# A new order of work on four engines in the front stage of a two-layer cross-attention kernel

## The diff under test

The projections of the keys and of the second layer's values (`turned_product` into k0 and v1) move from the start of step l into step l - 1, one between the two `hidden` products and one behind `key_values`, and go to the banks TURN and OUT. `values_and_keys` moves to the start of the step and uses banks 5 and 3. `key_features` moves behind the output product, `key_values` behind the second `hidden`. VectorE and ScalarE follow the new order. The normed query rows get a tile of their own (`r`, over `q1`) in place of `z`. GpSimd adds the two bias rows to x behind the split of the keys, where it did so ahead of it.

```diff
+        r = q1[:, :, :].rearrange("p (i h) e -> p i (h e)", i=TPG)
+        VK = (5, 3)
 # PE, one step
             def step(l, a, b):
                 if l.live:
-                    due(pe, ctx_evac, l.n + 1)
-                    due(pe, on_evac, TPG * l.n - 1)
-                    turned_product(bank(PAIR0), w0T[:, WK], ctxT, k0_mm)
-                    due(pe, on_evac, TPG * l.n - 1)
-                    turned_product(bank(PAIR0 + 1), keep["wkv"][:, :, D:2 * D], ctxT, v1_mm)
+                    for i in range(TPG):
+                        values_and_keys(l, i)
                 if a.live:
+                    if l.live:
+                        due(pe, v1_evac, KC * l.n + KC)
                     due(pe, o_made, a.n + 1)
                     turn32(bank(OUT), y, o_turned)
...
+                if a.live:
+                    due(pe, o_evac, a.n + 1)
+                    row_product(bank(OUT), yT, w0T[:, WO], wo_mm)
                 if l.live:
                     due(pe, k0_evac, KC * l.n + KC)
-                    due(pe, v1_evac, KC * l.n + KC)
+                    due(pe, y_made, TPG * l.n + TPG)
+                    turn32(bank(TURN), y, y_turned)
+                    due(pe, v0_evac, TPG * l.n + TPG)
+                    due(pe, k1_evac, TPG * l.n + TPG)
                     due(pe, on_evac, TPG * l.n)
                     for i in range(TPG):
                         key_features(l, i)
-                if a.live:
-                    due(pe, o_evac, a.n + 1)
-                    row_product(bank(OUT), yT, w0T[:, WO], wo_mm)
-                if l.live:
-                    due(pe, y_made, TPG * l.n + TPG)
-                    turn32(bank(TURN), y, y_turned)
-                    due(pe, kp_evac, TPG * l.n + TPG)
-                    values_and_keys(l, 0)
                 if b.live:
                     due(pe, r_made, TPG * b.n + TPG)
-                    turn32(bank(HIDDEN), z, r_turned)
-                if l.live:
-                    values_and_keys(l, 1)
+                    turn32(bank(HIDDEN), r, r_turned)
...
+                if follows(l):
+                    context_turned(l.n + 1)
                 if a.live:
...
                     hidden(a, 0)
-                if l.live:
-                    key_values(l, 0)
-                    key_values(l, 1)
+                if follows(l):
+                    turned_keys(l.n + 1)
                 if a.live:
                     hidden(a, 1)
                 if l.live:
+                    key_values(l, 0)
+                    key_values(l, 1)
+                if follows(l):
+                    due(pe, x1_made, a.n + 1)
+                    turned_values(l.n + 1)
+                if l.live:
                     attend(l, 0)
                     attend(l, 1)
-                if follows(l):
-                    context_turned(l.n + 1)
 # ScalarE: keys_out and values_out are the old first eight lines, reading TURN and OUT;
 # v2 and y leave ahead of the key features
+                if follows(l):
+                    context_out(l.n + 1)
                 if a.live:
                     hidden(a, 0)
+                if follows(l):
+                    keys_out(l.n + 1)
+                if a.live:
+                    hidden(a, 1)
                 if l.live:
                     key_values(l, 0)
                     key_values(l, 1)
+                if follows(l):
+                    values_out(l.n + 1)
                 if a.live:
-                    hidden(a, 1)
+                    scaled(a, 0)
                 if l.live:
                     attended(l, 0)
-                if a.live:
-                    scaled(a, 0)
-                if l.live:
                     attended(l, 1)
-                if follows(l):
-                    context_out(l.n + 1)
                 if a.live:
                     scaled(a, 1)
 # VectorE
                 if l.live:
                     moments(l.n, NORM_A, stat, aggr)
+                    due(dve, v2_made, 2 * TPG * l.n)
+                    due(dve, k3_made, l.n)
+                    for i in range(TPG):
+                        values_and_keys(l, i)
                     normed(y, l.n, NORM_A, rstd_a, y_made)
...
-                    normed(z, b.n, NORM_Q, rstd_q, r_made)
-                if l.live:
-                    values_and_keys(l, 0)
+                    due(dve, qn_made, b.n)
+                    normed(r, b.n, NORM_Q, rstd_q, r_made)
...
-                    due(dve, r_turned, b.n + 1)
                     normed(z, a.n, NORM_F, gain, z_made)
...
-                if l.live:
-                    values_and_keys(l, 1)
 # GpSimd: the two additions to x_tiles (bo, bp) move from ahead of the four passes
 # that split the keys into k3 to behind them
```

More of the change, by code:

```diff
@@ L540, in values_and_keys @@
                     for c in range(KC):
-                        last = pe.matmul(bank(PAIR1 + i)[:, n * D:n * D + D], ctxT[:, c, i * P:i * P + P],
+                        last = pe.matmul(bank(VK[i])[:, n * D:n * D + D], ctxT[:, c, i * P:i * P + P],
                                          w[:, c, :], start=(c == 0), stop=(c == KC - 1))
@@ L555, in query_features @@
             def query_features(l, c):
-                for r in range(P // QR):
-                    q = slice(QR * r, QR * r + QR)
-                    last = pe.matmul(bank(PAIR0 + r)[:, GR * c:GR * c + GR], keep["bdq"][q, P * r:P * r + P],
+                for n in range(P // QR):
+                    q = slice(QR * n, QR * n + QR)
+                    last = pe.matmul(bank(PAIR0 + n)[:, GR * c:GR * c + GR], keep["bdq"][q, P * n:P * n + P],
                                      q0T[q, c, :], start=True, stop=True)
@@ L609, in values_turned, with turned_keys, turned_values @@
                     last.then_inc(v_turned, 1)
+            def turned_keys(n):
+                due(pe, ctx_evac, n + 1)
+                turned_product(bank(TURN), w0T[:, WK], ctxT, k0_mm)
+            def turned_values(n):
+                turned_product(bank(OUT), keep["wkv"][:, :, D:2 * D], ctxT, v1_mm)
             def step(l, a, b):
                 if l.live:
-                    due(pe, ctx_evac, l.n + 1)
-                    due(pe, on_evac, TPG * l.n - 1)
-                    turned_product(bank(PAIR0), w0T[:, WK], ctxT, k0_mm)
-                    due(pe, on_evac, TPG * l.n - 1)
-                    turned_product(bank(PAIR0 + 1), keep["wkv"][:, :, D:2 * D], ctxT, v1_mm)
+                    for i in range(TPG):
+                        values_and_keys(l, i)
                 if a.live:
+                    if l.live:
+                        due(pe, v1_evac, KC * l.n + KC)
                     due(pe, o_made, a.n + 1)
@@ L632, in step @@
                         last.then_inc(w2_mm, 1)
-                if l.live:
-                    due(pe, k0_evac, KC * l.n + KC)
-                    due(pe, v1_evac, KC * l.n + KC)
-                    due(pe, on_evac, TPG * l.n)
-                    for i in range(TPG):
-                        key_features(l, i)
                 if a.live:
@@ L644, in step @@
                 if l.live:
+                    due(pe, k0_evac, KC * l.n + KC)
                     due(pe, y_made, TPG * l.n + TPG)
                     turn32(bank(TURN), y, y_turned)
-                    due(pe, kp_evac, TPG * l.n + TPG)
-                    values_and_keys(l, 0)
+                    due(pe, v0_evac, TPG * l.n + TPG)
+                    due(pe, k1_evac, TPG * l.n + TPG)
+                    due(pe, on_evac, TPG * l.n)
+                    for i in range(TPG):
+                        key_features(l, i)
                 if b.live:
                     due(pe, r_made, TPG * b.n + TPG)
-                    turn32(bank(HIDDEN), z, r_turned)
-                if l.live:
-                    values_and_keys(l, 1)
+                    turn32(bank(HIDDEN), r, r_turned)
                 if first(l):
@@ L672, in step @@
                     due(pe, q0_evac, KC * l.n + KC)
-                    due(pe, v0_evac, TPG * l.n + TPG)
-                    due(pe, k1_evac, TPG * l.n + TPG)
+                    due(pe, kp_evac, TPG * l.n + TPG)
                     for c in range(KC):
                         query_features(l, c)
+                if follows(l):
+                    context_turned(l.n + 1)
                 if a.live:
@@ L702, in _ @@
             context_turned(0)
+            turned_keys(0)
+            turned_values(0)
             steps(pe, step)
@@ L744, in scaled, with keys_out, values_out @@
                                ).then_inc(hr_made, 1)
-            def step(l, a, b):
-                if l.live:
[L748 to L756, removed]
+            def keys_out(n):
+                due(act, kp_mm, TPG * n)
+                due(act, k0_mm, n + 1)
+                for c in range(KC):
+                    act.activation(k0T[:, c, :], bank(TURN)[:, c * GR:c * GR + GR], ACT.Identity,
+                                   bias=keep["bk0"][:, c:c + 1]).then_inc(k0_evac, 1)
```

(41 more changed lines are left out.)

## The computation

```python
x = x + L0_xattn(layernorm(x), ctx)   # linear attention inside each batch, 16 heads of 16
#   q' = relu(q Wqf), k' = relu(k Wkf);  kv = k'^T v;  out = (q' kv) / (q' sum(k'));  out Wo + bo
x = x + L0_ffn(layernorm(x))          # rms norm * gamma, int8 rows, ternary weights, gelu, int8 rows
x = x + L1_xattn(layernorm(x), ctx)   # softmax attention over all 2048 keys
#   q, k, v = projections + bias; q, k rounded to 127 levels for each row and head
#   out Wp + bp
x = x + L1_ffn(x)                     # four experts, silu(gate) * up
```

## Baseline

| what | value |
|---|---|
| median of three runs | 1054.2 us (1053.26 to 1062.42) |
| profiled execution, its own time | 1068.52 us |
| span of the profiled execution | 1066.8 us |
| mean granted TensorE clock | 0.835 of full speed |
| busy over the span | PE 766.9, VectorE 887.2, ScalarE 717.8, GpSimd 647.2 us |
| the softmax attention's first scores on the chain that ended last | at 358.9 us |
| `values_and_keys`, PE, one tile | 1.89 us |
| `values_and_keys`, VectorE, one tile (two additions) | 0.42 + 0.41 us |
| `turned_product`, PE, one of four in a step | 1.89 us |
| `key_features`, PE, both tiles | 1.17 us |
| `key_values`, PE, both tiles | 6.15 us |
| bias on x in GpSimd, one group | 1.26 and 1.32 us |

### Profiler output for the unedited kernel

One profiled execution on the slowest core, in us unless ns is written; L12 is line 12 of the kernel. 1 busy time (PEld: TensorE's weight loads), 2 busy tenths in 40 slices (PEclk: granted clock), 3 DMA queues, 4 the chain that ended last, 5 costly groups with the idle time before them and its releaser, 6 DMA issues.

```text
span 1066.8 us, 22129 instructions
## 1 busy us (share of the span) xinstructions
PE 766.9 (72%) x7479; PEld 484.6 (45%) x7573; DVE 887.2 (83%) x1638; ACT 717.8 (67%) x774; POOL 647.2 (61%) x637
## 2 busy tenths in 40 slices
PE   5988988887853366767667667676766667767798
PEld 4867777776733023333333333233333333334697
DVE  4667678678864599999999999999999999997343
ACT  3454344444422399988998989999998998897120
POOL 4222213132211089988988988898898898898200
PEclk9868768889766688898998988988788897797799
DMA  7211331233231776667656656655665665656600
GB/s 262 45 33 29 70 74 22 54 72 65 45 44 21 193 105 120 124 109 119 125 107 118 123 108 119 119 113 114 119 119 108 119 119 108 119 108 115 73 40 40
DMA packets 358216, 102.33 MB, mean 96 GB/s; under 512 B 345606, under 2 KB 356124, under 8 KB 358172
## 3 DMA queue, kind: packets, MB, share of 16 engines
q1 hardware_dynamic: 357968, 101.76, 49.2%
q10 hardware_dynamic: 204, 0.02, 0.0%
HBM read 12.34 MB, written 2.10 MB: 14 GB/s over the span
## 4 chain that ended last, share of the span: by engine, by line
DVE 30%; issue 28%; PE 6%; DVEq 1%; DMA 0%; POOL 0%; SPq 0%; POOLq 0%; ACT 0%
DVE s_score L1610 17%; DVE s_score L1618 11%; PE ps L1298 2%; PE ps L1257 1%; PE ps L1561 1%; PE ps L1308 1%; PE ps L1282 0%; PE ps L1584 0%; DVE qT L1398 0%; DVE qT L1384 0%; DVEq L1608 0%; DMA qT<-x_all 0%; DVE s_stats L1388 0%; POOL s_rstd L1441 0%; DVE s_rz L1625 0%
## 5 line engine op out<-in xcount | busy, mean ns | idle before, releaser
L1657 ACT ACTIVATE s_prob<-s_score,s_bias,sq_tile 128x2048 uint8<-128x2048 f32 x256 | 536.0, 2094 | 61.6 <-POOL s_bias L1675 59.6
L1684 POOL TENSOR_SCALAR s_pT<-v1T 128x2048 bf16<-128x2048 uint8 x256 | 486.8, 1902 | 22.2 <-PE ps L1584 1.0
L1561 PE MATMUL ps<-kT,v1T 128*128 128x512 bf16 x938 | 343.1, 447 | 214.8 <-DVE s_score L1618 187.1
L1618 DVE TENSOR_SCALAR_CACHE_REDUCE s_score<-ps,s_smax 128x1024 f32<-128x1024 f32 x256 | 327.9, 1281 | 0.7 <-PE ps L1561 0.7
L1610 DVE TENSOR_SCALAR_CACHE_REDUCE s_score<-ps 128x1024 f32<-128x1024 f32 x256 | 312.4, 1221 | 10.9 <-PE ps L1561 10.6
L1561 PEld LDWEIGHTS ps<-kT,v1T 128*128 128x128 bf16 x1024 | 63.0, 100 | 361.6 <-DVE s_score L1618 343.5
L1584 PEld LDWEIGHTS ps<-w,s_pT 128*128 128x128 bf16 x4096 | 148.9, 100 | 85.4 <-issue 38.6
L1584 PE MATMUL ps<-w,s_pT 128*128 128x16 bf16 x4096 | 145.8, 172 | 3.7 <-POOL s_pT L1684 3.7
L1675 POOL TENSOR_SCALAR s_bias<-s_smax,sq_tile 128x1 f32<-128x1 f32 x256 | 68.5, 267 | 55.8 <-DVE s_score L1618 35.0
L1120 POOL TENSOR_SCALAR f_var_q<-f_mv 128x2 f32<-128x2 f32 x8 | 1.8, 223 | 81.3 <-DVE f_mv L836 81.3
L571 PEld LDWEIGHTS ps<-f_v,f_kp 128*128 128x128 f32 x256 | 47.9, 289 | 3.0 <-ACT f_v L787 1.6
(11 more groups left out here) (162 smaller groups left out, 998.2 us busy)
## 6 DMA issues: line engine op xcount, KB each, us to landing
v1T<-qT SPq DMA_DIRECT2D x32, 128.0 KB, 2.9
v1T<-s_prob SPq DMA_TRANSPOSE x256, 3.1
ctx<-in_ctx SPq DMA_DIRECT2D x8, 256.0 KB, 3.0
qT<-in_L_ffn_w SPq DMA_DIRECT2D x2, 1024.0 KB, 6.9
gu<-in_L_ffn_gate_up_proj SPq DMA_DIRECT2D x4, 512.0 KB, 5.9
qT<-x_all SPq DMA_DIRECT2D x16, 128.0 KB, 5.6
out<-qT SPq DMA_DIRECT2D x4, 512.0 KB, 2.7
x_all<-in_x SPq DMA_DIRECT2D x1, 1792.0 KB, 12.3
```

Source lines behind the costliest of these rows:

```text
L1561: last = pe.matmul(bank((SA[at.k % 2], SB)[half] + n), q_tile[:, at.slot(), at.head() // 2, at.head() % 2, :], keep["kT"][:, at.head() // ...
L1618: dve.tensor_scalar(score[:, n, HALF:ROWS], both(SB), 1.0, smax[:, n, 0:1], ALU.mult, ALU.max, accum_out=smax[:, n, 1:2]).then_inc(max_b, 1)
L1657: act.activation(prob[:, at.k % NP, :], score[:, n, :], ACT.Exp, bias=bias[:, n:n + 1], scale=sq_tile[:, at.slot(), 0, at.head():at.head() ...
L1684: pool.tensor_scalar(pT[:, v.k % NV, :, :].rearrange("p (w j) q -> p w j q", j=2), words[:, v.k % NW, :].bitcast(U8).rearrange("p (w q j) ...
```

## Expected

A front-stage ring across VectorE, DMA and TensorE was taken to bound the 33.42 us step; -2.45 + 0.8 + 1.4 gave -0.3 us, about -2 us over seven steps, hence 1051 us, range 1040 to 1060.

## Measured

Faster: a run takes 2.7% less time than it did.

| | before | after |
|---|---|---|
| median | 1056.8 us (4 runs, 1053.26 to 1062.42) | 1031.56 us (4 runs, 1028.98 to 1035.35) |
| span of the profiled execution | 1066.8 us | 1027.3 us |
| first scores of the softmax attention on VectorE | 359.59 us | 321.33 us |
| first hidden product to the next, five steps (first at 102.21 and 91.46 us) | 37.47, 37.44, 37.46, 33.42, 32.84 us | 29.45, 30.05, 29.48, 29.50, 30.83 us |

The ratio is 0.9728, with a 95% interval of 0.9673 to 0.9783: 27 parts in a thousand faster, outside the forecast range.

What follows compares the result with a forecast made beforehand.

Steps and rivals of the forecast that it cites:

- A steady step: Front stage, about a third of the span: one step of the kernel before was taken as 33.42 us.
- A ring over VectorE, a DMA and TensorE: Front stage: VectorE makes z, a DMA turns it, TensorE waits 2.68 us; this cycle sets the 33.42 us step.
- VectorE's half: Front-stage VectorE and DMA part, 12.18 us: additions leave, z's norm shortens, a gain wait joins; about -2.45 us.
- TensorE's half: Front-stage TensorE part, 21.24 us: values-and-keys products enter, key features and context transpose with its wait leave; about +0.8 us.
- a new wait: TensorE waits for the hidden rows' second rounding, now later in ScalarE's list: operand 8.4 us behind values product, +1.4 us.
- The sum, -0.3 us a step: Front-stage step: -2.45 + 0.8 + 1.4 = -0.3 us, about -2 us over some seven steps.
- Filling and draining the pipeline: Start and end of the front-stage pipeline, taken as neutral.
- The strongest way to the other side: ScalarE's longer list delays hidden rows another 1.5 us a step, TensorE waits, about 1065 us; slower by over 1%: 0.09.
- The rival: Experiments' alternative for the front-stage gain: shorter VectorE chain and new order gained, TensorE's clock a by-product; no chance given.

Runs made afterwards that it cites:

- the last two experiments: Kernel before with bias rows moved behind the key split and nine spare matmuls in the context wait, 1044.48 us; beside it the changed kernel unaltered, 1032.97 us.

## Afterwards

### Why the prediction was wrong

The largest part of the outcome, about half of it, is TensorE's granted clock, which the forecast took as constant; the rest is a shorter chain on VectorE and the new order of work, which the forecast set off against costs that did not come. In every step of the kernel before, TensorE stood still for about 2.7 us, waiting for z (the normed, rounded rows of the feed-forward block, turned by a DMA), and in all but one of seven steps it ran the work behind that wait at 1.2 GHz. The change cut the wait to 1.39 us, and the clock stays at 2.4 GHz through the steady steps.

What the clock is worth by itself two pairs of runs show. Ten spare matmuls in that wait, with nothing else changed, made the kernel before 15.7 us faster (1046.8 against 1062.6 us). In the changed order with GpSimd's bias rows put back ahead of the split of the keys, the kernel took 1056.0 us, and eight spare matmuls in the wait brought that down to 1041.8 us, 14.2 us. The bias rows alone, moved in the kernel before, made it 21.5 us faster (1041.0), by the clock and by a shorter norm of z together. With the clock held up by spare matmuls the new order was worth 5.1 us (1046.8 to 1041.8 us), and the shorter norm of z some 10 us more, from there to the changed kernel's 1031.6 us (not measured side by side).

Point by point:

- *A steady step takes 33.42 us.* This did not hold. That was one step; the three ahead of it took 37.47, 37.44 and 37.46 us in the same trace and the one behind it 32.84, with the same instructions. These would have shown that TensorE's durations were not constants: 33.4, 29.2 and 26.1 us busy for the same records. For the number it mattered less than the next failure: from 33.42 us to the measured 29.5 us a step are 3.9 us, some 27 us over seven steps, where the medians differ by 25.2 us.
- *A ring over VectorE, a DMA and TensorE sets the step, not one full engine.* Held. The changed kernel's TensorE still waits for z (1.39 us), for the hidden rows (0.57 and 0.35 us) and for the normed query rows (1.56 us, where it was 0.59).
- *VectorE's half gets 2.45 us shorter.* Held closely. From the output addition to the end of z's rounding it took 9.47 us (235.82 to 245.29) and takes 7.03 us (200.20 to 207.23). The norm of z fell to 0.73 us, forecast 0.70, and the wait for GpSimd's gain is 0.58 us, forecast 0.6. In part this is luck: the three terms named for it (1.66 us of additions gone, 1.69 us off the norm, 0.6 us of wait) add up to 2.75 us, not 2.45, and the 0.3 us between have no source. The trace has it: the records of these short additions overlap (they start 0.33 us apart and last 0.42), so that taking them out gave 1.4 us and not 1.66.
- *TensorE's half gets 0.8 us longer, and 1.4 us of a new wait joins it.* This is the step that made the number wrong, and the term in it that was mis-sized is the time of TensorE's own products, carried over as measured at half clock. From the first hidden product to the end of the output product it took 21.06 us (214.58 to 235.64) and takes 19.22 us (209.94 to 229.16): 1.8 us shorter, not 2.2 longer. Of the 4.0 us between these, 3.3 are two products that I took at their old durations: `key_values`, 6.15 us and now 3.68, and the second hidden product, 1.89 and now 1.03. Both were at half clock in the step that I read. The new wait, for the second rounding of the hidden rows, came as forecast in place, and smaller, 0.9 us in two pieces, of which 0.3 us was there before; the second weights of the hidden rows started 7.7 us behind the values product (218.64 to 226.38), where I had put 8.4.
- *The sum, -0.3 us a step.* With the two durations at full clock the same sum gives -3.6 us, and 29.8 us a step; measured are 29.5. Against the steps of 37.4 us the gain is 7.9 us. In steady steps it can be laid out along one path of runs: 37.4 to 33.4 us by filling the wait for z; to 32.0 by moving the bias rows in its place, which also shortens VectorE's chain; to 31.2 by filling the wait for the context as well; to 29.5 by the new order. Along another path the shares would differ. Clock and order work together: in the old order the full clock made the 33.4 us step only 0.6 us shorter (32.8), since the time won went into waits (2.59 us for the turned context in place of 0.91), while the new order has no wait for the context.
- *Filling and draining the pipeline are neutral.* Held. From the start of the span to the hidden product of the first group it took 63.9 us and takes 62.3; from that of the last group to the first scores 45.2 and 46.2.
- *The strongest way to the other side, a longer wait for the hidden rows.* It did not come; those waits add up to 0.9 us.

The rival, that the change gained by a shorter chain and its order with the clock a by-product, holds for the other half: 3.3 us a step from the full-clock step of the kernel before (32.8 us) to the changed one, 1.7 us of it by the order alone once the bias rows are moved and the wait for the context is filled. The new order also has no place where TensorE waits for the context: its products stand between the hidden products and behind `key_values`, where their operand is ready.

What stays open: why one execution of the kernel before had three steps of 37.4 us, one of 33.4 and one of 32.8 with the clock up throughout, with the same wait of 2.68 to 2.72 us ahead of each; and how a 3.33 us wait in one step of the changed kernel with its bias rows put back left the clock up, when 3.28 us in the next one did not. No run here separates the length of a wait from what TensorE did around it.

### What to carry to other kernels

Before a TensorE duration goes into a sum, read the granted clock of its stretch and compare the same group in several steps: when the same records take 3.7 us in one and 6.2 in another, the clock is a term of its own, and a change of 1 us in a wait may move it. Look at more than one pair of steps: here five in a row had three different lengths. To price the clock, fill the wait with spare matmuls: an edit of four lines that leaves the order alone. After each wait that is closed look for the next, since here a second one opened between the steps and gave 3.3 us back. And see what GpSimd does beside short VectorE passes on SBUF: moving two off-path additions about 15 us later in the step was worth 2% by itself, the clock's part included.

### What the runs showed of the hardware

- The clock fell near a wait, but not at a fixed place in it. In the kernel before it was 1.00 in the empty two microseconds and for about 1.5 us of the work behind, then 0.50, so the price stood in the rows of other products than the one that waited. With the bias rows moved alone it fell where a wait of 2.65 us for the context ended (1.00 from 160 to 162 us, 0.50 from 162.5, where the work began). In the changed kernel with its bias rows put back it fell inside a wait of 3.45 us: 0.50 from 161.5 us on, while TensorE stood still until 162.99, so that the first product behind it ran slow too.
- Waits of one length had different results: behind 2.68 us the same 32 records took 6.15 us in one step and 3.68 us in the next, in one execution. Behind waits of 1.2 to 1.4 us no slow product shows in the steady steps.
- More work made the kernel faster: ten spare 512-column matmuls a step, 2.1 us of TensorE, cut 15.7 us.
- VectorE's `tensor_scalar` on SBUF waited out GpSimd's additions rather than slowing in proportion. Two passes of the norm took 0.70 to 0.73 us in all and 2.39 us beside GpSimd's two additions of 1.26 and 1.32 us, ending at 208.14 where the second addition ended at 207.99. A pass of 32 elements, 0.17 us elsewhere, took 0.81 us and ended at 218.08 with GpSimd's subtraction (218.05). The Trainium skill, "Advanced Engine Details and Errata", section "VectorE Performance Modes", says that VectorE's second SBUF port is shared with GpSimd, so that GpSimd's instructions and VectorE's two-port ones block each other; the trace agrees for `tensor_scalar`.
- It went the other way too, and then it is GpSimd that pays. The two-input VectorE pass that scales q took its usual 0.69 us and started 0.01 to 0.02 us ahead of a GpSimd subtraction; the subtraction took 1.69 to 1.70 us in the five steady steps of either kernel where this happened, and 1.16 us where no such pass ran beside it; GpSimd's next instruction started 1.66 us behind its start in the first case and 1.12 in the second (changed kernel), so this is not only how the record is drawn. In the changed kernel the first addition of bias rows took 1.99 us in place of 1.27 where it began within a 1.63 us `tensor_scalar` of VectorE. Look at both engines' durations before saying that nothing was blocked.
- The kernel's spread goes with the clock: the seven runs of the kernel before beside the last two experiments ranged over 21.7 us (1052.17 to 1073.87) at mean clocks of 0.826 to 0.863, and those of the changed kernel over 6.8 (1029.24 to 1036.06) at 0.867 to 0.873.
